# Spreads and ninth rows on 32-row groups of TensorE, with the half taps' sums in a bank of their own

**Profile.** How to read it: one execution, slowest core, us unless ns; L and a number is a source line. 1 busy time by engine, 2 the same in 40 slices (tenths; PEclk the granted TensorE clock), 3 DMA queues, 4 the chain that set the end, 5 groups by cost and what they waited for, 6 DMA issues and landing times. The chain is left out here.

```text
span 213.7 us, 2198 instructions; the slowest of 8 cores (208.2 to 213.7 us)
## 1 busy us (share of the span) xinstructions
PE 182.1 (85%) x733; PEld 115.1 (54%) x733; DVE 117.0 (55%) x257; ACT 91.1 (43%) x180; POOL 56.2 (26%) x69
## 2 busy tenths in 40 slices
PE   0399959999999967879878597989799899999892
PEld 0388747777776324325565373559545455355431
DVE  0483569102236879500455679187479877576821
ACT  2375241010136654673135114257865575445503
POOL 9600200012000000000233005203366888742320
PEclk9999976999999999985889979999999999999997
DMA  7945000000000000000000000030101011101001
GB/s 201 281 134 214 3 0 2 0 0 3 2 0 0 0 0 0 0 3 0 0 0 0 0 0 0 3 110 14 37 28 45 30 38 37 50 24 49 3 0 51
DMA packets 3388, 7.27 MB, mean 34 GB/s; under 512 B 560, under 2 KB 2224, under 8 KB 3120
## 3 DMA queue, kind: packets, MB, share of 16 engines
q1 hardware_dynamic: 2176, 3.41, 5.2%
q10 hardware_dynamic: 432, 2.14, 3.1%
q0 software_dynamic: 768, 1.57, 2.5%
HBM read 6.00 MB, written 1.11 MB: 33 GB/s over the span
## 5 line engine op out<-in xcount | busy, mean ns | idle before, releaser
L469 PE MATMUL psum<-attn,c 128*128 128x512 f32 x108 | 28.3, 426 | 2.8 <-ACT c L870 2.7
L364 POOL DMA_INDIRECT G<-quad_table,ix x24 | 24.1, 1002 | 23.4 <-PE psum L708 17.3
L469 PEld LDWEIGHTS psum<-attn,c 128*128 128x128 f32 x108 | 21.5, 200 | 9.3 <-issue 3.2
L601 PE MATMUL psum<-xs,identr 128*128 128x512 f32 x64 | 20.6, 455 | 0.0
L1415 DVE TENSOR_TENSOR G<-psum,G 128x1024 f32<-128x1024 f32 x12 | 14.6, 1217 | 8.0 <-ACT G L1006 4.6
L330 POOL TENSOR_TENSOR work<-x 128x256 f32<-128x256 f32 x2 | 1.4, 719 | 59.3 <-DVE x L1229 59.3
L1002 ACT ACTIVATE G<-psum,wt 128x512 f32<-128x512 f32 x16 | 11.0, 687 | 10.9 <-PE psum L692 10.8
L601 PEld LDWEIGHTS psum<-xs,identr 128*128 128x128 f32 x64 | 12.9, 209 | 5.0 <-issue 2.6
L708 PE MATMUL psum<-c 128*128 128x512 f32 x24 | 10.5, 520 | 2.5 <-DVE G L1410 1.4
L714 PE MATMUL psum<-G,E 128*128 128x512 f32 x24 | 12.6, 607 | 0.0
L397 PE MATMUL psum<-wkvq,xs 128*128 128x256 f32 x24 | 4.8, 383 | 8.9 <-DVE xs L1072 8.9
(11 more groups left out here) (276 smaller groups left out, 346.1 us busy)
## 6 DMA issues: line engine op xcount, KB each, us to landing
G<-in_spread SPq DMA_DIRECT2D x1, 1152.0 KB, 5.2
wt<-in_rest ACTq DMA_DIRECT2D x1, 1127.0 KB, 12.5
G<-in_convs SPq DMA_DIRECT2D x1, 576.0 KB, 11.1
G<-in_convs ACTq DMA_DIRECT2D x1, 576.0 KB, 13.4
quad_table<-work SPq DMA_DIRECT2D x1, 576.0 KB, 3.4
xin<-in_x SPq DMA_DIRECT2D x1, 512.0 KB, 6.0
out_x<-res SPq DMA_DIRECT2D x4, 128.0 KB, 1.8
wa<-in_first ACTq DMA_DIRECT2D x1, 385.0 KB, 6.2
```

The lines of the kernel that those rows point to most:

```text
L364: pool.indirect_dma_start(gathers[:, h, k, t, :], None, table, bass.IndirectOffsetOnAxis(ap=ix[:, at:at + 1], axis=0)).then_inc(gathered[K ...
L469: m = mm(bank(banks[h]), cw[:, i, tap * C:(tap + 1) * C], attn[:, j, dy + HR * h:dy + HR * h + HR, dx:dx + W], start=n == 0, stop=n == 26)
L601: mm(bank(b), identr[:], half_of(xs[:, 0, :], 0), start=True, stop=True)
```

**Starting point.**

| what | us |
|---|---|
| median of 3 runs | 213.56 (213.26 to 213.62) |
| the profiled execution | 215.49 |
| its span, slowest core (core 7) | 213.7 |
| spans of the other cores | 208.2 to 210.1 |
| TensorE busy | 182.1 (85%) |
| VectorE busy | 117.0 (55%) |
| ScalarE busy | 91.1 (43%) |
| GpSimd busy | 56.2 (26%) |
| L714 ninth-row products, x24, busy | 12.6 |
| L734, L735 table products, x24 each, busy | 12.3, 12.2 |
| L692, L699, L708, L705 spreads, busy | 12.2, 4.9, 10.5, 1.7 |
| L1415 VectorE products, x12, mean | 1.217 |
| L1429 VectorE picks, x12, mean | 0.685 |

**Reference program.**

```python
def _dcn(h, woff, boff, w2, b2):
    off = conv3x3(h, woff) + boff
    o = off[:, :18].reshape(B, 9, 2, H, W)
    mask = sigmoid(off[:, 18:])
    y = o[:, :, 0] + base_y[None]
    x = o[:, :, 1] + base_x[None]
    samp = _bilinear(h, y, x) * mask[:, None]      # h sampled at y, x for each of 9 taps
    return einsum('bckhw,ock->bohw', samp, w2.reshape(32, 32, 9)) + b2[None, :, None, None]
h = relu(bn1(conv1x1(x, w1)))                      # 32 channels
h = relu(bn2(_dcn(h, woff, boff, w2, dcn_b)))
return relu(bn3(conv1x1(h, w3)) + x)
```

**Change tried.** The turned columns of a tap now stand on 32 rows of their own (high parts, low parts, hot rows), so a spread of one tap reads 32 rows and not 128, and `sel` shrinks from 18 matrices to 6. `tabe` holds every tap in all four groups of 32 rows, and a ninth-row product reads 32 rows. Ninth rows are issued two units at a time, spreads in the order row 0, column, row 1, hot. Units go round three banks, and what the gathered taps sum to stands in the fourth, so the tap products of a half follow each other behind one item.

```diff
-SEL_X, SEL_Y, SEL_O, SEL_XP, SEL_YP = 0, KS, 3 * KS, 4 * KS, 4 * KS + 1
-SELS = 4 * KS + 2
-ROWS_IN = (0, 2, 3, 2)
+SEL_X, SEL_Y, SEL_O, SEL_XP, SEL_YP = 0, 1, 3, 4, 5
+SELS = 6
+ROWS_IN = (0, 2, 3, 3)
...
-TAKEN = (4, 6, 8, 13, 13, 14)
+TAKEN = (HALF_ITEMS,) * KG + (2 * HALF_ITEMS - 2,) * KG
...
-            pool.wait_ge(S["pv_ps"], 4)
-            g.memset(w2z[:], 0.0)
-            g.memset(tabe, 0.0).then_inc(S["w2d"], 1)
+            g.memset(w2z[:], 0.0).then_inc(S["w2d"], 1)
...
+            def group(i):
+                s, d = ITEMS[i]
+                return slice(32 * (d % KS), 32 * (d % KS) + 32)
...
-                at = SEL_XP if d is None else SEL_X + d % KS
-                mm(bank(4), sel[:, at, :], rows[s], start=True, stop=True).then_inc(S["col_ps"], 1)
+                if d is None:
+                    m = mm(bank(4), sel[:, SEL_XP, :], rows[s], start=True, stop=True)
+                else:
+                    m = mm(bank(4), sel[group(i), SEL_X, :], rows[s][group(i)], start=True, stop=True)
+                m.then_inc(S["col_ps"], 1)
...
-                mm(bank(5), sel[:, SEL_O + d % KS, :], rows[s], start=True, stop=True).then_inc(S["hot_ps"], 1)
+                mm(bank(5), sel[group(i), SEL_O, :], rows[s][group(i)], start=True, stop=True).then_inc(S["hot_ps"], 1)
...
-                    for c in range(2):
-                        m = mm(bank(6 + c), sel[:, SEL_Y + 2 * (d % KS) + c, :], rows[s], start=True, stop=True)
-                    m.then_inc(S["row_ps"], 1)
+                    m = mm(bank(6 + c), sel[group(i), SEL_Y + c, :], rows[s][group(i)], start=True, stop=True)
+                    if c == 1:
+                        m.then_inc(S["row_ps"], 1)
...
-                return mm(bank(u % 2), tabe[:, d, :], Mp[s], start=start, stop=not start)
+                r = slice(32 * (d % KS), 32 * (d % KS) + 32)
+                return mm(bank(u % 3), tabe[r, d, :], Mp[s][r], start=start, stop=not start)
+
+
+            def unit_bank(u):
+                if u >= 3:
+                    picks(pe, u - 3)
+                elif u == 2:
+                    pe.wait_ge(S["rows"], 2)
 
 
             def step(i):
                 s, d = ITEMS[i]
-                own = d is not None and i not in FIRSTS
-                if d is not None:
+                k = None if d is None else (d - SETS[s][1])
+                if k is not None:
                     u = UNITS.index(i)
-                    if u >= 2:
-                        picks(pe, u - 2)
-                    elif u == 1:
-                        pe.wait_ge(S["rows"], 2)
-                if own:
+                if k == 0:
+                    unit_bank(u)
+                elif k and k % 2 == 0:
+                    unit_bank(u)
                     ninth_rows(u, True)
+                    if i + 1 < len(ITEMS) and ITEMS[i + 1][0] == s:
+                        unit_bank(u + 1)
+                        ninth_rows(u + 1, True)
                 pe.wait_ge(S["M"], i + 1)
                 if i + 1 < len(ITEMS):
-                    row_spread(i + 1)
-                if d is None:
-                    ninth_rows(UNITS.index(i - 1), False).then_inc(S["unit_ps"], 1)
-                else:
-                    mm(bank(u % 2), tab[:, d, 0, :], half_of(Mu[u % 2], 0), start=not own, stop=False)
-                    m = mm(bank(u % 2), tab[:, d, 1, :], half_of(Mu[u % 2], 1), start=False, stop=own)
-                    if own:
-                        m.then_inc(S["unit_ps"], 1)
+                    row_spread(i + 1, 0)
                 if i + 2 < len(ITEMS):
                     column_spread(i + 2)
-                    if i + 2 in UNITS:
-                        hot_spread(UNITS.index(i + 2))
+                if i + 1 < len(ITEMS):
+                    row_spread(i + 1, 1)
+                if i + 2 in UNITS:
+                    hot_spread(i + 2)
+                if k is None:
+                    u = UNITS.index(i - 1)
+                    unit_bank(u + 1)
+                    ninth_rows(u, False).then_inc(S["unit_ps"], 1)
+                    ninth_rows(u + 1, True)
+                else:
+                    mm(bank(u % 3), tab[:, d, 0, :], half_of(Mu[u % 2], 0), start=k == 0, stop=False)
+                    m = mm(bank(u % 3), tab[:, d, 1, :], half_of(Mu[u % 2], 1), start=False, stop=k > 0)
+                    if k:
+                        m.then_inc(S["unit_ps"], 1)
...
-                mm(bank(3 - h)[:, 0:128], w2d[:, k, :], flipped[:, h, k, :], start=k == 0, stop=k == KG - 1).then_inc(S["tap_sum"], 1)
+                mm(bank(3)[:, 0:128], w2d[:, k, :], flipped[:, h, k, :], start=k == 0, stop=k == KG - 1).then_inc(S["tap_sum"], 1)
...
-                if c < 2:
-                    a_(to, fr, ACT.Copy).then_inc(S["tab"], 1)
-                else:
-                    for quad in range(4):
-                        r = slice(32 * quad, 32 * quad + 32)
-                        m = a_(to[r, :, quad::KS, :], fr[r, :, quad::KS, :], ACT.Copy)
-                    m.then_inc(S["tab"], 1)
+                a_(to, fr, ACT.Copy).then_inc(S["tab"], 1)
...
-                v.tensor_tensor(picked[u % 3], bank(u % 2), hot[u % 2], ALU.mult).then_inc(S["last" if n == KD - 1 else "picked"], 1)
+                v.tensor_tensor(picked[u % 3], bank(u % 3), hot[u % 2], ALU.mult).then_inc(S["last" if n == KD - 1 else "picked"], 1)
```

More of the change, by code:

```diff
@@ L207, in build @@
         sel_in = G[:, 18 * C + 4 * N:18 * C + 4 * N + SELS * 128]
-        sel = c1[:].rearrange("p a b -> p (a b)").rearrange("p (n m) -> p n m", m=128)
+        sel = c1[:].rearrange("p a b -> p (a b)")[:, 0:SELS * 128].rearrange("p (n m) -> p n m", m=128)
         free = G[:, KG * T * 128:]
@@ L222, in build @@
         steps = x1f[:, 384:384 + HT * KD * (SPAN + 1)].rearrange("p (n j) -> p n j", j=SPAN + 1)
+        wide_plain, wide_edges = kvf[:, N:2 * N], kvf[:, 0:HALF]
         tap_sums = f1T[:].rearrange("p a b -> p (a b)")
         spread4 = w("ident").rearrange("p (q j) -> p q j", q=4)
-        wide_plain, wide_edges = kvf[:, N:2 * N], kvf[:, 0:HALF]
         plain = kvf[0:32, N:2 * N]
         edges = kvf[0:32, 0:HALF]
-        turn = [q[:, g, 0:T * 96].rearrange("p (t n) -> p t n", t=T) for g in range(2)]
+        turn = [q[:, g, :].rearrange("p (t n) -> p t n", t=T) for g in range(2)]
         rows = [c2[:].rearrange("p a b -> p (a b)")[:, s * HALF:(s + 1) * HALF] for s in range(4)]
@@ L323, in _ @@
             pool.wait_ge(S["c1_ps"], 2)
-            g.tensor_copy(c1[:].rearrange("p a b -> p (a b)"), sel_in).then_inc(S["sel"], 1)
+            g.tensor_copy(c1[:].rearrange("p a b -> p (a b)")[:, 0:SELS * 128], sel_in).then_inc(S["sel"], 1)
             for h in range(2):
@@ L680, in rows_of @@
                 pe.wait_ge(S["turn"], s + 1)
+                if s == 3:
+                    pe.wait_ge(S["rows"], 3)
                 for t in range(HT):
-                    m = mm(bank(ROWS_IN[s])[0:96, 128 * t:128 * (t + 1)], turn[g][:, HT * h + t, :], identr[:], start=True, stop=True)
+                    m = mm(bank(ROWS_IN[s])[:, 128 * t:128 * (t + 1)], turn[g][:, HT * h + t, :], identr[:], start=True, stop=True)
                 m.then_inc(S["turn_ps"], 1)
+            def group(i):
+                s, d = ITEMS[i]
+                return slice(32 * (d % KS), 32 * (d % KS) + 32)
             def column_spread(i):
@@ L690, in column_spread @@
                     pe.wait_ge(S["away"], i)
-                at = SEL_XP if d is None else SEL_X + d % KS
-                mm(bank(4), sel[:, at, :], rows[s], start=True, stop=True).then_inc(S["col_ps"], 1)
-            def hot_spread(u):
-                s, d = ITEMS[UNITS[u]]
+                if d is None:
+                    m = mm(bank(4), sel[:, SEL_XP, :], rows[s], start=True, stop=True)
+                else:
+                    m = mm(bank(4), sel[group(i), SEL_X, :], rows[s][group(i)], start=True, stop=True)
@@ L697, in hot_spread, with row_spread @@
+                m.then_inc(S["col_ps"], 1)
+            def hot_spread(i):
+                s, d = ITEMS[i]
+                u = UNITS.index(i)
                 if u:
                     pe.wait_ge(S["hot"], u)
-                mm(bank(5), sel[:, SEL_O + d % KS, :], rows[s], start=True, stop=True).then_inc(S["hot_ps"], 1)
-            def row_spread(i):
+                mm(bank(5), sel[group(i), SEL_O, :], rows[s][group(i)], start=True, stop=True).then_inc(S["hot_ps"], 1)
+            def row_spread(i, c):
@@ L703, in row_spread @@
                 s, d = ITEMS[i]
                 if d is None:
-                    mm(bank(6), sel[:, SEL_YP, :], rows[s], start=True, stop=True).then_inc(S["row_ps"], 1)
-                else:
-                    for c in range(2):
-                        m = mm(bank(6 + c), sel[:, SEL_Y + 2 * (d % KS) + c, :], rows[s], start=True, stop=True)
-                    m.then_inc(S["row_ps"], 1)
+                    if c == 0:
```

(51 more changed lines are left out.)

**Forecast.** TensorE was taken to bound the sampling loop, with VectorE close behind. From 213.56 us, 4.2 us for the loop and 0.4 us for the single table copy were taken off: about 209.0 us, between 206.3 and 212.8 us.

**Effect.** The edit cost 6.0% of the run time.

| | us | ratio to before, 95% interval |
|---|---|---|
| before, median of 4 runs | 213.59 (213.26 to 213.69) | |
| changed, median of 4 runs | 229.54 (227.74 to 230.67) | 1.0605 (1.0499 to 1.0710) |

The changed kernel is slower: by 16 us between the medians, by 13 us by the ratio.

A forecast was written before the change was run, and what follows sets the result against it.

The forecast's parts named there:

- TensorE bounds the loop, and a unit costs it 3 x 0.86 + 4 x 0.24 us: Sampling loop, about 155 to 205 us: TensorE busy in nearly all; twelve units at 3.5 us make 42 us.
- Products on different groups of rows run side by side: Sampling loop: six pairs of ninth rows save 5.2 us and eight units' spreads 3.8 us of TensorE's work.
- Of 9 us of TensorE's work 3.6 to 5 us reach the end: Sampling loop: VectorE's part of the chain limits the gain to 1.8 to 2.5 us in each half.
- The single copy of the ninth-row table saves 0.4 us: Where TensorE waits for the ninth-row table: four 32-row copies (1.00 us) become one of about 0.6 us.
- Moved taps fill waits and cost little; the tail stays: Taps moved to the ends of the halves cost little; the tail after 205 us stays; no size given.
- The way to the other side: Loop: row groups do not overlap, paired ninth rows wait for banks, taps lump; about 214.3 us; slower given 0.08.

**Why the prediction was wrong.**

209.0 us was forecast and 229.54 us measured. The main cause is TensorE's clock: products that read 32 rows in the place of 128 let the granted clock fall from 1.00 (2.4 GHz) to 0.50 (1.2 GHz) in parts of the loop, and the table products, which the change does not touch, then take 1.87 us in the place of 0.86. With the height (and the layout that it needs) alone changed in the kernel before, its order, banks and taps kept, the time was 226.83 us, against 215.78 us for the kernel before beside it (ratio 1.0547, 1.0467 to 1.0627). With the changed kernel's order kept and its products over 128 rows again, the clock was at 1.00 in all but the first part of the loop and the time 221.52 us (ratio 1.0315, 1.0210 to 1.0421); with the same order and every product on the same 32 rows, so that nothing overlaps, 239.72 us (ratio 1.1149).

The new order is the second cause, and the two do not add up: the height alone costs 5.5%, the order alone, with 128 rows, 3.2%, and both together 6.0%. So the height by itself brings nearly the whole loss, while taking it back out of the changed kernel regains about half. Within the loop, in one execution of each kernel, the median over the eight cores was 53.4 us before, 58.9 us in the new order with 128 rows (some 1.6 us of it a fall of the clock at the loop's start), and 65.9 us in the changed kernel.

Point by point:

- **TensorE bounds the loop, and a unit costs it 3 x 0.86 + 4 x 0.24 us.** Right for the kernel before. The step that failed is that these durations, read at a granted clock of 1.00, were carried over to the changed kernel. The clock stood at 1.00 in every window of the loop and was taken as given; with 32-row products it fell to 0.50, on one core for 20.5 us on end (153.2 to 173.7 us), and a table product took 1.87 us in the place of 0.86. In the changed kernel the loop took 60.6 to 67.7 us, before 53.3 to 53.5 us.
- **Products on different groups of rows run side by side.** Right. Two ninth-row products, four passes, took 1.13 us together, where one alone took 0.86 us. The Trainium skill's page "TensorE: Matmul & The Clock Gate", section "Part 3: Packing small matmuls — row/col tiling", says that small products placed on different row groups overlap in the array, and the trace agrees.
- **Of 9 us of TensorE's work 3.6 to 5 us reach the end.** Mis-sized even at the full clock. The loop is 15 distances from one vector product to the next, and in the changed kernel 14 of them (all but the fourth) passed at 1.00 on at least one core. The shortest such distances sum to 50.6 us, against 51.5 us in the same order with 128 rows and 48.2 us before: an estimate, from these traces, that the lower height gave about 0.9 us of the loop and the new order took about 3 us. With the height alone changed in the old order, the shortest of all 15 sum to 51.9 us against 53.1 us, 1.2 us.
- **The single copy of the ninth-row table saves 0.4 us.** Right in size: ScalarE's copy took 0.49 us in the place of 1.00, and TensorE's wait for it 0.58 us in the place of 1.09, so 0.5 us.
- **Nothing was said of the hot spread's new place.** It was issued ahead of the table products, with one bank for all hot rows, so TensorE waited up to 1.16 us, and 2.5 to 2.6 us in all, for ScalarE's copy of the hot rows of the unit before, itself held by VectorE's pick; in the kernel before, where it stood behind the table products, TensorE's waits ahead of it came to 0.2 us on the slowest core. With 128-row products, moving it back shortened the loop by 1.3 us (57.2 to 55.9 us on cores without an early fall of the clock); the time went from 221.52 us (ratio 1.0315, 1.0210 to 1.0421) to 218.31 us (ratio 1.0162, 1.0023 to 1.0301). In the changed kernel itself moving it back showed no gain (229.22 us): the clock fell there as well.
- **Moved taps fill waits and cost little; the tail stays.** Not borne out. With 128-row products and the hot spread back in its place the loop was still 2.5 us longer than before (55.9 against 53.4 us) and the kernel 1.6% slower; which of the pairs, the banks and the taps does it was not tried. The tail behind the last vector product grew from 11.6 to 11.9 us to 13.1 to 13.2 us on four cores, where the clock was low.
- **The way to the other side** was named as row groups that do not overlap, with the banks' waits and the lumped taps, at 214.3 us. They overlap, and the kernel is slower still. The rival that mattered, a clock that falls although the products overlap, was missing.

Three things stay open. With 128-row products in the new layout, four or five of the eight cores still had the clock fall between 137 and 151 us, around the loop's start (the first distance was 4.3 to 4.5 us there and 2.7 to 2.8 us on the others), and one of them again at 155 us. The profiled kernel before has no such fall, while every kernel with the new layout has it on some cores, the one in the old order too; what in the layout does it was not isolated. Why 32 rows rather than 128 move the clock is not shown by any trace, only that they do, with the order held. And wherever 32-row products ran here, 128-row ones ran between them: whether the height itself counts or the change between two heights was not told apart.

**What to carry to other kernels.**

Read the granted clock beside the busy share before a product is made smaller: where TensorE's clock is at its full level, cutting the rows that its products read can cost the clock of its other products too, and here that was more than the overlap gave. Test the lower products alone, with the order kept, before an order is built on them. And when an instruction is moved ahead of the long ones in an in-order queue, look at what it waits for: the long ones were hiding that wait.

**What the runs showed of the hardware.**

- Height and clock: with TensorE busy for 3.15 us of a 5 us window in 128-row products the granted clock stayed 1.00; with 3.80 us of 5, mostly in 32-row products of the same order, it read 0.96, and 0.50 in the next window. The Trainium skill's page "TensorE: Matmul & The Clock Gate", section "Why this matters for your kernels", advises against idle gaps between products, since the clock drops behind them; here the kernel with less idle time lost the clock and the one with more kept it, so idle time alone does not tell which of them loses it.
- More work need not cost time: with 32 further 128-row products, about 7 us of TensorE's work at the full clock, the changed kernel took 225.72 us in the place of 229.54 us (ratios 1.0497 and 1.0605, with intervals that overlap), at a slightly higher mean clock of the dies (0.935 to 0.948 against 0.922 to 0.933).
- Cores of one program lose the clock at different places: the loop took from 60.6 to 67.7 us on the eight cores of one execution of the changed kernel, and 53.3 to 53.5 us on those of the kernel before.
